# Input layer's gate functions ahead of later normalising, last input chunk in another bank, first coefficients moved, unread products in pairs

## The chip, the cores and the metric

The kernel runs on one core of a Trainium2 chip. The metric is the device time in microseconds (us) of one execution. Each kernel is given by the median of several runs; one more execution is taken with a profile.

## The reference

For x of 16 x 128 x 128 (float32), with the context and the condition as weights of both directions of a gated recurrence (`mingru`) and a block of attention and experts:

```python
def mingru(x, Wz, bz, Wh, bh):
    z = sigmoid(x @ Wz.T + bz)
    h_tilde = tanh(x @ Wh.T + bh)
    a = clip(1.0 - z, 1e-8, 1.0 - 1e-8)
    return linear_scan(a, z * h_tilde)        # h[t] = a[t] * h[t-1] + b[t]

def stack(x):                                 # forward; backward on the flipped x
    h = x
    for i in range(4):
        h_new = mingru(h, ctx[i], cond[i], ctx[i], cond[i])
        if i > 0:
            h_new = h_new + h
        h = layernorm(h_new, gamma, beta)
    return h

x = x + concat(stack(xn), flip(stack(flip(xn)))) @ fusion_W.T + fusion_b   # xn = layernorm(x)
x = x + ffn(layernorm(x))     # 16-head attention, layer norm, one of four experts per row, layer norm
```

Both gates use one weight matrix, so that one product serves sigmoid and tanh, and in the first layer both directions.

## The kernel before

The 16 tiles of x (one tile is 128 positions of 128 dims) form four chunks of 512 columns. A layer has eight steps k: chunk k // 2, direction k % 2 (forward, backward). Steps go in four windows j = 0 to 3 of one chunk each; the work of a chunk is spread over three later windows, across the border of layers (`first=-PAIRS`). Each engine has its own instruction queue, written out by hand in the same order of windows, and semaphores count the steps done.

The stages of a step: TensorE's `gate_in` (L736) multiplies a chunk by the gate weights into bank 0 or 1; ScalarE's `gates` (L1123) takes sigmoid (L1131) and tanh (L1133); GpSimd's `decay` (L462) clips; VectorE's `inflow` (L1386) and `scan` (L1394) run the recurrence; TensorE's `to_rows` (L749) transposes the scan into rows of banks 2 to 5 (`rows_bank`) and from layer 1 on adds the old h (L763); VectorE's `stats` (L1405) takes the statistics of a chunk's pair of steps; GpSimd's `layer_norm` (L473) makes its coefficients, eight short operations, of which the power (L493) is longest; the normalising is done by VectorE's `norm` (L1413, L1421) for one step in four and by ScalarE's `norm` (L1135, L1141) for the others; TensorE's `to_cols` (L767) transposes back into bank 6, and ScalarE's `affine` (L1146) writes h and raises `h_ready`.

The input x is normalised first: chunks 0 and 1 by VectorE, 2 and 3 by ScalarE's `x_norm` (L1169) with coefficients from GpSimd's `x_coefficients` (L513); TensorE's `turn_x` (L727) transposes a chunk, and ScalarE's `x_cols` (L1118) copies it out of its bank. In the first layer `gate_in` waits for that copy. `add_bias` (L503) adds the fusion bias to x, which is read after the last layer. In window 1 TensorE also transposes the fusion weights into bank 6, and ScalarE copies them (`fwT`); after window 2 ScalarE does four small preparations (L1191 to L1195).

`unread(n)` (L713) multiplies the identity by itself n times into the last quarter of bank 6 (unless told otherwise); nothing reads the result. In the profile each product is recorded as two matmuls of line L716.

ScalarE's queue in the first layer is: gates of window 0, copy of chunk 1, normalising of chunk 2, gates of window 1, copy of chunk 2, normalising of chunk 3, fusion weights, gates of window 2, copy of chunk 3, the small preparations, gates of window 3. GpSimd's is: decay 0, x-coefficients of chunks 2 and 3, decay of window 1, `add_bias(0)`, decay of window 2, `layer_norm(0, 0)`, decay of window 3, `layer_norm(0, 1)` and `(0, 2)`.

Of the kernel before, what the change touches and what calls it, by code (L numbers as in the profile page):

```python
# [43 lines left out]
ACT = mybir.ActivationFunctionType  # L44
# [33 lines left out]
def build(nc, x, ctx_w, cond, fusion_w, fusion_b, ln_gamma, ln_beta, wq, bq, wk, bk, wv, bv, wo, bo,  # L78
# [7 lines left out]
    with ExitStack() as stack:  # L86
# [176 lines left out]
        def col(r):  # L263
            return vec[:, r:r + 1]
# [108 lines left out]
        def rows_bank(k):  # L373
            return bank[2 + k % 4]

        cols_bank, b_bank = bank[6], bank[7]

        def norm_done(l, k):
# [68 lines left out]
        def _(pool):  # L447
# [14 lines left out]
            def decay(l, k, dirs=1):  # L462
                n, i = l * STEPS + k, k % 4
                wait(pool, "keep_r", n + dirs)
                wait(pool, "s_ready", n - 2)
                for d in ((k % 2,) if dirs == 1 else (0, 1)):
                    keep = slice(1, P) if d == 0 else slice(0, P - 1)
                    pool.tensor_scalar(a_buf[d][:, (k // 2) % 2, :, keep], tiles(keep_buf[:, i, :])[:, :, keep],  # L468
                                       CLAMP_HI, CLAMP_LO, ALU.min, ALU.max).then_inc(s["decay"], 1)
# [3 lines left out]
            def layer_norm(l, j):  # L473
                m = l * PAIRS + j

                def after(i):
                    pool.wait_ge(s["ln_p"], LN_LINKS * m + i)

                slot = j % PAIRS
                mean_e, mean_o = pair_st[:, slot, :, 1], pair_st[:, slot, :, 4]  # L480
                diff, v, var4, r = (ln_tmp[:, i, :] for i in range(4))
                wait(pool, "st_r", m + 1)
                pool.tensor_tensor(diff, mean_e, mean_o, ALU.subtract).then_inc(s["ln_p"], 1)
                pool.tensor_tensor(ln_sum[:, :, :], pair_st[:, slot, :, 1:3], pair_st[:, slot, :, 4:6],
                                   ALU.add).then_inc(s["ln_p"], 1)
                after(1)
                pool.tensor_tensor(var4, diff, diff, ALU.mult).then_inc(s["ln_p"], 1)
                after(2)
                pool.tensor_scalar(v, ln_sum[:, :, 1], 4.0 / P, 4.0 * EPS, ALU.mult, ALU.add).then_inc(s["ln_p"], 1)
                after(4)  # L490
                pool.tensor_tensor(v, v, var4, ALU.add).then_inc(s["ln_p"], 1)
                after(5)
                pool.tensor_tensor(r, v, minus_half[:, :], ALU.pow).then_inc(s["ln_p"], 1)  # L493
                after(6)
                if m >= PAIRS:
                    for k in (2 * j, 2 * j + 1):
                        wait(pool, *norm_done(l - 1, k))
                pool.tensor_scalar(pair_co[:, slot, 0, :], r, -2.0, 1.0, ALU.mult, ALU.mult).then_inc(s["ln_p"], 1)
                pool.tensor_tensor(pair_co[:, slot, 1, :], ln_sum[:, :, 0], r, ALU.mult).then_inc(s["ln_p"], 1)
                after(8)  # L500
                pool.sem_inc(s["coef"], 1)
# [59 lines left out]
            decay(0, 0, dirs=2)  # L561
            x_coefficients(1, slice(TPC, 3 * TPC))
            decay(0, 2, dirs=2)
            pool.wait_ge(s["fb_in"], 16)
            add_bias(0)
            decay(0, 4, dirs=2)
            layer_norm(0, 0)
            decay(0, 6, dirs=2)
            layer_norm(0, 1)
            layer_norm(0, 2)  # L570
# [138 lines left out]
        def _(pe):  # L709
            def turn(dst, src, n=P):  # L710
                return pe.transpose(dst, src, ident[0:n, 0:n])  # L711

            def unread(n, dst=bank[6]):  # L713

                for _ in range(n):
                    pe.matmul(dst[:, 3 * P:4 * P], ident[:, :], ident[:, :], start=True, stop=True)  # L716
# [10 lines left out]
            def turn_x(c):  # L727
                if c < 2:
                    pe.wait_ge(s["x_norm"], c + 1)
                else:  # L730
                    pe.wait_ge(s["x_norm_act"], c - 1)
                for t in range(TPC):
                    last = turn(rows_bank(c)[:, t * P:(t + 1) * P], n_buf[:, c, t, :])
                last.then_inc(s["x_rowsT"], 1)

            def gate_in(l, k, layer0=False):  # L736
# [11 lines left out]

            def to_rows(l, k):  # L749
                n, m = l * STEPS + k, l * PAIRS + k // 2  # L750
                if l == 0 and 0 <= k < 4:
                    pe.wait_ge(s["x_cols"], k + 1)
                wait(pe, "s_ready", n + 1)
                if m >= 2:
                    wait(pe, *norm_done(l, k - 4))
                src = h[k % 2][:, chunk_of(k)]
                for t in range(TPC):
                    dst = rows_bank(k)[:, t * P:(t + 1) * P]
                    last = pe.matmul(dst, s_buf[:, k % 4, t * P:(t + 1) * P], ident[:, :], is_transpose=True,  # L759
                                     start=True, stop=(n < STEPS))  # L760
                    if n < STEPS:
                        continue
                    last = pe.matmul(dst, src[:, t * P:(t + 1) * P], ident[:, :], is_transpose=True,  # L763
                                     start=False, stop=True)
                last.then_inc(s["rows_ready"], 1)
# [13 lines left out]
            def window(l, j, first=0, last=PAIRS, layer0=False):  # L779

                gate_in(l, 2 * j, layer0)
                if (l, j) == (0, 0):
                    unread(8)
                if layer0 and j < NG - 1:
                    turn_x(j + 1)
                if first <= j - 1 < last:
                    to_rows(l, 2 * j - 2)
                if first <= j - 3 < last:
                    to_cols(l, 2 * j - 6)
                if not layer0:  # L790
                    gate_in(l, 2 * j + 1)
                if first <= j - 1 < last:
                    to_rows(l, 2 * j - 1)
                if first <= j - 3 < last:
                    to_cols(l, 2 * j - 5)

            for j in range(PAIRS):
                window(0, j, layer0=True)
                unread((0, 2, 6, 0)[j])
                if j == 1:  # L800
                    pe.wait_ge(s["fw_in"], 16)
                    for a in range(2):
                        last = turn(bank[6][:, a * P:(a + 1) * P], fw_rows[:, a, :])
                    last.then_inc(s["prep_T"], 1)
                    pe.wait_ge(s["prep_cols"], 3)
# [290 lines left out]
        def _(act):  # L1096
# [20 lines left out]

            def x_cols(c):  # L1118
                act.wait_ge(s["x_rowsT"], c + 1)
                act.activation(xT[:, c * CHUNK:(c + 1) * CHUNK], rows_bank(c)[:, :], ACT.Identity,  # L1120
                               scale=-1.0 if c else 1.0).then_inc(s["x_cols"], 1)

            def gates(l, k, layer0=False):  # L1123
# [45 lines left out]
            def x_norm(c):  # L1169

                act.wait_ge(s["x_co_r"], 2)
                for i in range(TPC):
                    at = TPC * (c - 1) + i
                    last = act.activation(n_buf[:, c, i, :], x_rows[:, TPC * c + i, :], ACT.Identity,  # L1174
                                          scale=x_co[:, 0, at:at + 1], bias=x_co[:, 1, at:at + 1])
                last.then_inc(s["x_norm_act"], 1)

            x_cols(0)
            for j in range(PAIRS):
                window(0, j, layer0=True)  # L1180
                if j < NG - 1:
                    x_cols(j + 1)
                if j < 2:
                    x_norm(j + 2)
                if j == 1:
                    act.wait_ge(s["prep_T"], 3)
                    act.activation(fwT[:, :, :], bank[6][:, 0:2 * P].rearrange("p (a h) -> p a h", a=2),
                                   ACT.Identity).then_inc(s["prep_cols"], 1)
                if j == 2:
                    act.wait_ge(s["rw_in"], 16)  # L1190
                    act.activation(diag[:, P:P + 1], rw_s[:, :], ACT.Identity, scale=col(R_G1)).then_inc(s["prep_cols"], 1)  # L1191
                    act.activation(diag[:, P + 1:P + 2], rw_s[:, :], ACT.Identity, scale=col(R_B1LN))
                    act.wait_ge(s["prep_cols"], 4)
                    act.activation(diag[:, 0:P], ident[:, :], ACT.Identity, scale=diag[:, P:P + 1]).then_inc(s["diag_r"], 1)
                    act.activation(bv_cols[:, :], ident[:, :], ACT.Identity, scale=0.0, bias=col(R_BV)).then_inc(s["bv_c"], 1)  # L1195
            for l in range(1, LAYERS):
                for j in range(PAIRS):
                    window(l, j, first=-PAIRS)
# [563 lines left out]
```

## Time and profile before

| what | value |
|---|---|
| median of three runs | 316.57 us (316.56 to 319.41) |
| the profiled execution | 318.71 us |
| its span in the trace | 317.00 us |
| TensorE busy | 254.6 us (80%) |
| VectorE busy | 233.3 us (74%) |
| ScalarE busy | 190.3 us (60%) |
| GpSimd busy | 178.7 us (56%) |
| mean granted TensorE clock | 0.928 of 2.4 GHz |

The busy times are sums over engines that work side by side; idle time of an engine matters only where another waits for it. The first layer runs from about 10 to 35 us, layers 1 to 3 to about 120 us; attention and experts follow. Times in the rows below are counted from the start of the span.

### The profile page before, as it was taken

To read this page: it belongs to the slowest core of one execution; us is meant where nothing else is said; L and a number is where in the kernel's file an instruction comes from. 1 tells how busy PE (TensorE), PEld (TensorE's weight loads), DVE (VectorE), ACT (ScalarE), POOL (GpSimd) and SP (SyncE) were. 2 spreads that over 40 slices of the span, in tenths; PEclk is the share of its full clock that TensorE was granted. 3 is DMA by queue.
4 is the path that set the end of the run, shared out by engine and by line. 5 is a ranking of instruction groups with operands and counts; after the bars stand their busy time and mean duration, and the time that the engine had idled before them with its cause. 6 is when DMAs were issued, how large, how long until landed. Compare 5 with 4: busy or idle time off the path is not lost.

```text
span 317.0 us, 7441 instructions
## 1 busy us (share of the span) xinstructions
PE 254.6 (80%) x2399; PEld 176.4 (56%) x2399; DVE 233.3 (74%) x619; ACT 190.3 (60%) x415; POOL 178.7 (56%) x381
## 2 busy tenths in 40 slices
PE   6855678786696869985999998999899969499950
PEld 5643455455455448453555564555555858388850
DVE  5748778979879799843467579669887778638880
ACT  5366679698977898855557544756456324244410
POOL 4556756566756567846454376547223446735675
PEclk9779789799978999998999998899999998979995
DMA  4799970000000000000000000100033354547500
GB/s 138 202 330 334 336 207 0 0 2 1 1 2 1 0 2 1 0 2 0 3 2 3 2 2 0 61 12 2 19 115 108 113 142 135 158 119 193 157 25 22
DMA packets 22013, 23.38 MB, mean 74 GB/s; under 512 B 1842, under 2 KB 18639, under 8 KB 21975
## 3 DMA queue, kind: packets, MB, share of 16 engines
q1 hardware_dynamic: 20598, 19.72, 21.7%
q0 software_dynamic: 1376, 3.18, 2.8%
q8 instruction: 20, 0.33, 0.4%
q14 instruction: 19, 0.15, 0.1%
HBM read 10.80 MB, written 12.29 MB: 73 GB/s over the span
## 4 chain that ended last, share of the span: by engine, by line
PE 37%; DVE 28%; POOL 14%; issue 9%; DMA 4%; ACT 4%; DVEq 2%; SPq 1%; POOLq 1%; ACTq 0%
PE scores L889 7%; PE bank L940 6%; POOL ln_tmp L493 4%; PE bank L711 4%; DVE pair_st L1409 4%; DVE mneg L1517 3%; PE scores L746 3%; DVE early L1403 3%; DVE early L1421 2%; PE scores L759 2%; DMA late<-sorted_rows 2%; DVE h_fwd L1685 2%; PE scores L905 2%; POOL a_both L468 2%; DVE sums L1525 1%
## 5 line engine op out<-in xcount | busy, mean ns | idle before, releaser
L1517 DVE TENSOR_REDUCE mneg<-scores 128x8 bf16<-128x1024 f32 x32 | 38.9, 1219 | 28.3 <-PE scores L889 28.2
L1248 ACT ACTIVATE probs<-scores 128x1024 f32<-128x1024 f32 x32 | 33.0, 1030 | 33.2 <-PE scores L909 33.2
L1403 DVE TENSOR_TENSOR_SCAN early<-a_both,bank 128x512 f32<-128x512 f32 x32 | 38.6, 1209 | 2.2 <-issue 1.7
L468 POOL TENSOR_SCALAR a_both<-early 128x508 f32<-128x508 f32 x32 | 19.6, 612 | 27.9 <-ACT early L1131 24.3
L622 POOL DMA_INDIRECT sorted_rows<-pay,place x16 | 16.2, 1013 | 21.7 <-DVE place L1575 18.1
L759 PE MATMUL scores<-ident,early 128*128 128x128 f32 x64 | 16.2, 320 | 13.9 <-DVE early L1421 13.9
L493 POOL TENSOR_TENSOR ln_tmp<-ln_tmp,minus_half 128x8 f32<-128x8 f32 x16 | 26.4, 1648 | 1.3
L711 PE MATMUL bank<-ident,early 128*128 128x128 f32 x136 | 23.4, 301 | 3.4 <-ACT early L1174 3.3
L1391 DVE SCALAR_TENSOR_TENSOR bank<-early,scores 128x512 f32<-128x512 f32 x28 | 19.3, 689 | 9.3 <-ACT scores L1133 8.6
L1131 ACT ACTIVATE early<-scores,gate_wT 128x512 f32<-128x512 f32 x28 | 19.9, 709 | 10.4 <-PE scores L746 4.3
L1322 ACT ACTIVATE h_fwd<-scores,b_at 128x128 f32<-128x128 f32 x47 | 14.3, 365 | 17.2 <-PE scores L1045 17.1
L1060 PE MATMUL bank<-w_s,h_fwd 128*128 x152 | 21.8, 289 | 3.1 <-DVE h_fwd L1685 3.1
L1045 PE MATMUL scores<-h_bwd,w_of 128*128 128x128 f32 x152 | 22.6, 295 | 1.8 <-issue 0.6
L759 PE MATMUL bank<-ident,early 128*128 128x128 f32 x64 | 14.3, 287 | 10.9 <-ACT early L1141 9.8
L1141 ACT ACTIVATE early<-bank,pair_co 128x128 f32<-128x128 f32 x60 | 22.6, 488 | 0.0
L759 PEld LDWEIGHTS scores<-ident,early 128*128 128x128 f32 x64 | 10.2, 166 | 22.0 <-issue 21.8
L1045 PEld LDWEIGHTS scores<-h_bwd,w_of 128*128 128x128 f32 x152 | 20.0, 204 | 4.2 <-issue 4.1
L1060 PEld LDWEIGHTS bank<-w_s,h_fwd 128*128 128x128 f32 x152 | 19.6, 202 | 4.4 <-issue 4.4
L711 PEld LDWEIGHTS bank<-ident,early 128*128 128x128 f32 x136 | 17.7, 154 | 6.0 <-ACT early L1174 4.1
L889 PE MATMUL scores<-k_even,q_cols 32*128 32x512 f32 x64 | 19.2, 699 | 2.2 <-DVE mneg L1517 2.2
L759 PEld LDWEIGHTS bank<-ident,early 128*128 128x128 f32 x64 | 8.9, 146 | 21.4 <-issue 20.1
L689 POOL DMA_INDIRECT out_dram<-late x15 | 15.2, 1013 | 9.5 <-DVE late L1704 7.0
(254 smaller groups left out, 724.0 us busy)
## 6 DMA issues: line engine op xcount, KB each, us to landing
sorted_rows<-blank SPq DMA_DIRECT2D x1, 8710.0 KB, 32.9
w_of<-in_L_ffn_W_dram SPq DMA_DIRECT2D x19, 256.0 KB, 2.9
late<-sorted_rows SPq DMA_DIRECT2D x15, 130.0 KB, 2.5
x_rows<-in_x_dram SPq DMA_DIRECT2D x4, 256.0 KB, 3.1
w_s<-in_L_ffn_W_dram SPq DMA_DIRECT2D x4, 256.0 KB, 4.3
x_rows<-sorted_rows SPq DMA_DIRECT2D x4, 130.0 KB, 2.6
ctx_rows<-in_ctx_dram SPq DMA_DIRECT2D x1, 256.0 KB, 3.2
ctx_rows<-in_L_ffn_b_dram SPq DMA_DIRECT2D x1, 256.0 KB, 32.9
```

The costliest lines, as they stand in the source:

```text
L468: pool.tensor_scalar(a_buf[d][:, (k // 2) % 2, :, keep], tiles(keep_buf[:, i, :])[:, :, keep], CLAMP_HI, CLAMP_LO, ALU.min, ALU.max).then_ ...
L493: pool.tensor_tensor(r, v, minus_half[:, :], ALU.pow).then_inc(s["ln_p"], 1)
L711: return pe.transpose(dst, src, ident[0:n, 0:n])
L759: last = pe.matmul(dst, s_buf[:, k % 4, t * P:(t + 1) * P], ident[:, :], is_transpose=True, start=True, stop=(n < STEPS))
L889: last = pe.matmul(scores[:, max_at(n, h) + i, :], q_cols[rows, g % 2, at], k_own[g % 2][rows, t, :, :].rearrange("p j c -> p (j c)"), sta ...
L1045: last = pe.matmul(hidden_half(i, c), w1_of[:, i % W1_BUFS, cols], xs[:, i % 4, :], start=True, stop=True)
L1060: last = pe.matmul(dst, hidT[:, i % 2, c * P:(c + 1) * P], w2_s[:, bass.ds(at + c * P, P)], start=False, stop=(c == FC - 1))
L1131: act.activation(keep_buf[:, i, :], src, ACT.Sigmoid, bias=w[:, P + 1:P + 2], scale=-sign).then_inc(s["keep_r"], dirs)
L1141: last = act.activation(n_buf[:, k % 4, i, :], rows_bank(k)[:, i * P:(i + 1) * P], ACT.Identity, scale=pair_co[:, slot, 0, at + i:at + i + 1],
L1248: act.activation(probs[:, n % 2, :, :].rearrange("p (i h j) q -> p h i j q", i=2, j=4)[:, h], exp_banks, ACT.Exp, scale=SCALE).then_inc(s[ ...
L1403: dve.tensor_tensor_scan(out_s, a, b, 0.0, ALU.mult, ALU.add).then_inc(s["s_ready"], 1)
L1517: dve.tensor_reduce(mneg[:, n % 2, h::2, 0:4], high_banks if max_at(n, h) else low_banks, AX.X, ALU.max, negate=True).then_inc(s["mx_r"], 1)
```

## The change

`x_bank` puts the transposes of the last input chunk into bank 6 instead of bank 5, and `to_rows` of step 3 no longer waits for that chunk's copy. In the first layer ScalarE runs the gate functions of window 1 ahead of normalising chunk 2, those of window 2 ahead of normalising chunk 3, and copies chunk 3 after the small preparations; TensorE transposes chunks 2 and 3 after the scans' rows of windows 1 and 2 instead of before them. GpSimd makes the first coefficients ahead of the decay of window 2, and `add_bias(0)` comes after that decay. The six unread products after window 2 move behind the first product of window 3. In every window of layers 1 to 3 TensorE waits for one more `h_ready` and then does two unread products (even j) or six (odd j) ahead of `to_rows`.

```diff
--- before.py
+++ after.py
@@ -373,6 +373,9 @@
         def rows_bank(k):
             return bank[2 + k % 4]
 
+        def x_bank(c):
+            return bank[6] if c == NG - 1 else rows_bank(c)
+
         cols_bank, b_bank = bank[6], bank[7]
 
         def norm_done(l, k):
@@ -561,10 +564,10 @@
             decay(0, 0, dirs=2)
             x_coefficients(1, slice(TPC, 3 * TPC))
             decay(0, 2, dirs=2)
+            layer_norm(0, 0)
+            decay(0, 4, dirs=2)
             pool.wait_ge(s["fb_in"], 16)
             add_bias(0)
-            decay(0, 4, dirs=2)
-            layer_norm(0, 0)
             decay(0, 6, dirs=2)
             layer_norm(0, 1)
             layer_norm(0, 2)
@@ -730,7 +733,7 @@
                 else:
                     pe.wait_ge(s["x_norm_act"], c - 1)
                 for t in range(TPC):
-                    last = turn(rows_bank(c)[:, t * P:(t + 1) * P], n_buf[:, c, t, :])
+                    last = turn(x_bank(c)[:, t * P:(t + 1) * P], n_buf[:, c, t, :])
                 last.then_inc(s["x_rowsT"], 1)
 
             def gate_in(l, k, layer0=False):
@@ -748,7 +751,7 @@
 
             def to_rows(l, k):
                 n, m = l * STEPS + k, l * PAIRS + k // 2
-                if l == 0 and 0 <= k < 4:
+                if l == 0 and k < NG - 1:
                     pe.wait_ge(s["x_cols"], k + 1)
                 wait(pe, "s_ready", n + 1)
                 if m >= 2:
@@ -781,8 +784,12 @@
                 gate_in(l, 2 * j, layer0)
                 if (l, j) == (0, 0):
                     unread(8)
-                if layer0 and j < NG - 1:
-                    turn_x(j + 1)
+                    turn_x(1)
+                if (l, j) == (0, PAIRS - 1):
+                    unread(6)
+                if not layer0:
+                    pe.wait_ge(s["h_ready"], l * STEPS + 2 * j - 6)
+                    unread(6 if j % 2 else 2)
                 if first <= j - 1 < last:
                     to_rows(l, 2 * j - 2)
                 if first <= j - 3 < last:
@@ -791,12 +798,14 @@
                     gate_in(l, 2 * j + 1)
                 if first <= j - 1 < last:
                     to_rows(l, 2 * j - 1)
+                if layer0 and 1 <= j < NG - 1:
+                    turn_x(j + 1)
                 if first <= j - 3 < last:
                     to_cols(l, 2 * j - 5)
 
             for j in range(PAIRS):
                 window(0, j, layer0=True)
-                unread((0, 2, 6, 0)[j])
+                unread(2 if j == 1 else 0)
                 if j == 1:
                     pe.wait_ge(s["fw_in"], 16)
                     for a in range(2):
@@ -1117,7 +1126,7 @@
 
             def x_cols(c):
                 act.wait_ge(s["x_rowsT"], c + 1)
-                act.activation(xT[:, c * CHUNK:(c + 1) * CHUNK], rows_bank(c)[:, :], ACT.Identity,
+                act.activation(xT[:, c * CHUNK:(c + 1) * CHUNK], x_bank(c)[:, :], ACT.Identity,
                                scale=-1.0 if c else 1.0).then_inc(s["x_cols"], 1)
 
             def gates(l, k, layer0=False):
@@ -1178,10 +1187,10 @@
             x_cols(0)
             for j in range(PAIRS):
                 window(0, j, layer0=True)
-                if j < NG - 1:
+                if 1 <= j < NG - 1:
+                    x_norm(j + 1)
+                if j < NG - 2:
                     x_cols(j + 1)
-                if j < 2:
-                    x_norm(j + 2)
                 if j == 1:
                     act.wait_ge(s["prep_T"], 3)
                     act.activation(fwT[:, :, :], bank[6][:, 0:2 * P].rearrange("p (a h) -> p a h", a=2),
@@ -1193,6 +1202,7 @@
                     act.wait_ge(s["prep_cols"], 4)
                     act.activation(diag[:, 0:P], ident[:, :], ACT.Identity, scale=diag[:, P:P + 1]).then_inc(s["diag_r"], 1)
                     act.activation(bv_cols[:, :], ident[:, :], ACT.Identity, scale=0.0, bias=col(R_BV)).then_inc(s["bv_c"], 1)
+                    x_cols(NG - 1)
             for l in range(1, LAYERS):
                 for j in range(PAIRS):
                     window(l, j, first=-PAIRS)
```

## Rows read from the trace of the kernel before

**Rows 1.** The page, part 4: the chain that ended last, by engine

```profile
PE 37%; DVE 28%; POOL 14%; issue 9%; DMA 4%; ACT 4%; DVEq 2%; SPq 1%; POOLq 1%; ACTq 0%
```

**Rows 2.** ScalarE by time, first layer: start, us, engine, line, operation, out<-in, idle before

```profile
17.81 1.65 ACT L1174 ACTIVATE early<-x_rows,x_co 128x128 f32<-128x128 f32 x4 [2.81 <-POOLq L534]
...
21.15 1.64 ACT L1174 ACTIVATE early<-x_rows,x_co 128x128 f32<-128x128 f32 x4
...
23.05 0.39 ACT L1187 ACTIVATE fwT<-bank 128x256 f32<-128x256 f32 x1 [0.26 <-PE bank L711]
...
24.71 0.69 ACT L1131 ACTIVATE early<-scores,gate_wT 128x512 f32<-128x512 f32 x1 [1.28 <-PE scores L741]
...
26.35 0.30 ACT L1191 ACTIVATE diag<-rw_s,vec 128x1 f32<-128x1 f32 x1
...
27.01 0.40 ACT L1195 ACTIVATE bv_cols<-ident,vec 128x128 f32<-128x128 f32 x1
...
29.46 0.69 ACT L1131 ACTIVATE early<-scores,gate_wT 128x512 f32<-128x512 f32 x1 [2.05 <-issue]
...
30.62 1.51 ACT L1141 ACTIVATE early<-scores,pair_co 128x128 f32<-128x128 f32 x4
...
36.44 0.69 ACT L1131 ACTIVATE early<-scores,gate_wT 128x512 f32<-128x512 f32 x1 [0.56 <-PE scores L746]
```

**Rows 3.** TensorE by time, first layer and start of the second

```profile
19.51 1.11 PE L711 MATMUL bank<-ident,early 128*128 128x128 f32 x4 [3.27 <-ACT early L1174]
...
23.53 1.10 PE L741 MATMUL scores<-early,gate_wT 128*128 128x512 f32 x2 [0.52 <-issue]
...
27.01 1.50 PE L716 MATMUL bank<-ident 128*128 128x128 f32 x12
...
28.35 1.02 PE L741 MATMUL scores<-early,gate_wT 128*128 128x512 f32 x2
...
40.94 1.92 PE L746 MATMUL scores<-h_bwd,gate_wT 128*128 128x512 f32 x2
```

**Rows 4.** GpSimd and VectorE by time, first layer

```profile
20.12 1.30 POOL L468 TENSOR_SCALAR a_both<-early 128x508 f32<-128x508 f32 x2 [2.39 <-ACT early L1131]
...
26.87 0.21 POOL L483 TENSOR_TENSOR ln_tmp<-pair_st 128x8 f32<-128x8 f32 x1
...
29.96 0.20 POOL L499 TENSOR_TENSOR pair_co<-ln_sum,ln_tmp 128x8 f32<-128x8 f32 x1
...
20.66 0.70 DVE L1391 SCALAR_TENSOR_TENSOR bank<-early,scores 128x512 f32<-128x512 f32 x1 [3.90 <-ACT scores L1133]
```

**Rows 5.** TensorE by time: the first transpose of each odd window after it

```profile
46.27 0.30 PE L759 MATMUL scores<-ident,early 128*128 128x128 f32 x1 [1.69 <-DVE early L1421]
...
59.09 0.30 PE L759 MATMUL scores<-ident,early 128*128 128x128 f32 x1 [2.02 <-DVE early L1421]
...
73.27 0.30 PE L759 MATMUL scores<-ident,early 128*128 128x128 f32 x1 [1.91 <-DVE early L1421]
...
86.08 0.30 PE L759 MATMUL scores<-ident,early 128*128 128x128 f32 x1 [2.02 <-DVE early L1421]
...
100.26 0.30 PE L759 MATMUL scores<-ident,early 128*128 128x128 f32 x1 [2.21 <-DVE early L1421]
...
114.44 0.30 PE L759 MATMUL scores<-ident,early 128*128 128x128 f32 x1 [1.72 <-DVE early L1421]
```

**Rows 6.** One microsecond by engine: PE, PEld, DVE, ACT, POOL, granted clock, DMA

```profile
60.00:61.00 1.00, 1.00 (x6) 1.00 (x5) 0.90 (x4) 0.00 (x0) 0.66 (x3) 0.50 0.00 0
```

**Rows 7.** An even window, by time: TensorE, ScalarE, VectorE

```profile
78.48 0.30 PE L759 MATMUL bank<-ident,early 128*128 128x128 f32 x1 [0.68 <-ACT early L1141]
...
78.19 0.81 ACT L1148 ACTIVATE h_bwd<-bank,neg_beta,neg_gamma 128x512 f32<-128x512 f32 x1
...
82.03 0.78 ACT L1131 ACTIVATE early<-scores,gate_wT 128x512 f32<-128x512 f32 x1
...
80.77 0.88 DVE L1409 BATCH_NORM_STATS2 pair_st<-bank 128x6 f32<-128x128 f32 x4
```

## The prediction

> **What bounds the kernel now.** I read the engine shares first, then the chain of waits, then the timelines of the four engines over the first 120 us, which is where every edit lies. No engine holds the whole span: the chain passes from TensorE to VectorE to GpSimd [rows 1], so I ask in each stretch which wait ends last. In layers 1 to 3 the pace shows at one place. In every odd window (j = 1, 3) the first transpose waits about 2 us for a normalisation on VectorE (L1421) [rows 5]. These six rows start 12.82, 14.18, 12.81, 14.18 and 14.18 us apart. After three of them TensorE ran at half its clock: in the microsecond from 60 it is busy throughout, at 0.50 of 2.4 GHz, that is 1.2 GHz [rows 6]. Before that it had stood idle for 2.02 us and had then only turned tiles. So three of five double windows are long by 1.36 to 1.37 us, and the other two show what the same work takes at the full clock.
>
> In layer 0 the reader is to see VectorE idle 3.90 us before it can form the second inflow [rows 4]. It waits for gate functions that ScalarE runs only after four x-normalisations (17.81 to 19.46), which themselves waited for GpSimd [rows 2]. TensorE idles 3.27 us for the same four [rows 3], with the transposes of the first scans queued behind them.
>
> **Layers 1 to 3: products in pairs.** Removed: nothing. Added: a wait and 6 products in odd windows, 2 in even ones, 48 in all. Six products are recorded as twelve matmuls and take 1.50 us [rows 3], 0.25 us each at the full clock; at half the clock I take twice that.
>
> *Odd window.* At 86.08 the transpose ends an idle time of 2.02 us, so the gate product before it ended at 84.06 [rows 5]. Six products fill 84.1 to 85.6 there, 0.5 us before the transposes may start: they cost nothing as long as VectorE's normalisation is the cover. At half clock they would take 3.0 us and end at 87.1, 1.0 us late. What was 3.4 us from one product to the next (84.06 to the following gate product, which comes behind 1.3 us of transposes) becomes under 2 us. I expect the clock to stay up there: three times 1.36 us, 4.1 us gained. Bounds: 0, if the products do not hold the clock, and 4.1.
>
> *Even window.* Here the added wait is for the affine step of chunk 2j-7 on ScalarE (78.19 to 79.00), while the transposes behind it started at 78.48 [rows 7]. With 0.1 us for the hop and 0.5 us for two products they start at 79.6, 1.1 us later. Who waits? Eight transposes take 0.9 us, so they end at 80.5, and VectorE reads them at 80.77. Four more (0.4 us) and the next gate product (1.0 us), pushed along on TensorE's queue, end at 82.0, and ScalarE turns to it at 82.03 [rows 7]. The delay just fits in the slack that is there. I take 0; the bounds are 0 and 0.3 us in each of five even windows, 1.5 us (in the first window of layer 1 the affine step is long done). No gain beyond the 12.82 follows, since VectorE's scan and normalisation order then sets the pace.
>
> **Layer 0: moved work, followed through.** I move each start by the waits that are left, with 0.05 to 0.15 us for a hop between engines.
>
> 1. The product of chunk 1 ends at 16.24 as before (19.51 less 3.27 [rows 3]). The gate functions follow at 16.3 instead of after 19.46, and hold ScalarE 1.16 us (29.46 to 30.62 [rows 2]). TensorE turns the first scans into rows in the same gap. The x-normalisations still wait for GpSimd until 17.8 and stay at 17.81: moving them behind costs nothing.
> 2. VectorE's second inflow moves from 20.66 to 17.7. GpSimd's decay comes behind its x-coefficients at 17.85 and takes 1.30 us [rows 4], so the scan starts at 19.25 and the first statistics are complete at 21.2.
> 3. GpSimd then does the first coefficients, 26.87 to 30.16 before, 3.3 us [rows 4]. They end at 24.5, 5.7 us earlier. They stand ahead of the next decay, which can't start before its gate function anyway (24.1): 0.4 us of delay at most. The bias sum behind them has no reader in this stretch.
> 4. The last chunks' transposes stay where x-normalisation puts them (19.51). Then two products (0.9 us at the half clock that the 1.11 us of these four transposes shows), the fusion weights, and their copy of 0.39 us, no longer behind another 1.64 us of normalising: gate product 2 starts at 22.1 instead of 23.53 [rows 3] and its gate functions at 23.4 instead of 24.71 [rows 2].
> 5. Here the change gives something back. ScalarE now does 1.64 us of normalising and then the four small steps (26.35 to 27.41, 1.06 us [rows 2]) *before* it copies the last chunk. Gate functions end at 24.6, normalising at 26.2, small steps at 27.1; the chunk's transposes run beside these. Copy (0.6 us) and hop bring gate product 3 to 27.8 at best, against 28.35 [rows 3]. Before, it stood behind six products; now these stand behind it.
> 6. From 23.2 to 27.8 TensorE has no product, only transposes: 4.6 us, longer than the stretches before the falls in [rows 5]. I therefore put transposes and gate product 3 at half clock: product from 28.1 to 29.9 (1.92 us at that clock [rows 3]), gate functions at 30.0, 0.5 us *later* than 29.46. Normalisation ends at 32.7, affine at 33.3, the next transposes are back at the full clock, and the first gate functions of layer 1 start at 35.0 against 36.44 [rows 2]: 1.45 us gained.
> 7. The next stretch without a product is 3.4 us, from 35.3 (two products now follow the gate product) to 38.75. Before it was longer and the gate product at 40.94 ran at half clock (1.92 us [rows 3]). If it does so again the gain stays 1.45 us; if not, another 1.4 us come, 2.85 in all. As 3.4 us is just the length after which three of five windows fell, I take a value between the two: 2.0 us.
>
> The bank of the last chunk frees its old bank for the scan rows of chunk 3; that wait was never last, so nothing.
>
> *A rule weighed.* In [rows 6] TensorE is fully busy with transposes while its clock is at 0.50. The Trainium skill, page "TensorE: Matmul & The Clock Gate", section "Part 4: PE-mode transpose", says that work in transpose mode does not count as TensorE activity for the clock as other matmuls do; the row agrees. The rule speaks against step 6, where transposes fill the stretch. If the clock stayed up there, gate functions would start at 28.9, layer 0 would give 3.4 us, and the time would be 311.2 instead of 312.6.
>
> **The sum.** The profiled execution took 318.71 us (span 317.00 and 1.71 around it). 318.71 - 4.1 - 2.0 = 312.6 us. The median shown is 316.57, 2.1 us below that execution, about one and a half of the long double windows. I don't take these 2.1 us off: if the faster runs have fewer long windows, the changed kernel ends at the same place. If they are lower for another reason, it ends at 310.5.
>
> **The rivals.**
> - *The clock falls in the layers anyway*, or the median runs have no long windows to lose. Then layer 0 alone counts: 316.7 from the profiled run, 314.6 from the median. For it: where the fall comes varies between windows that look alike. Against: the stretch without a product is nearly halved. Chance 0.20.
> - *Layer 0 gives nothing*: step 6's half clock and the later third gate product also hold back the decay and coefficients of chunk pair 2. 318.71 - 4.1 = 314.6. Against: the last chunk's path regains 1 us at full clock behind it. Chance 0.09.
> - *Slower: the added wait in even windows.* If the two products run at half clock (1.0 us) and eight transposes with them (1.7 us by the doubled pace), rows end at 81.8, 1.0 us after VectorE's 80.77. Five windows, 5 us; with 1.45 us from layer 0, 322.3. It decides when rows come after 80.77, only 0.3 us after my 80.5. Against: even windows have shown no half clock of their own. Chance 0.06.
> - *More*: both doubtful stretches at full clock, and the median's 2.1 us too: 309. Chance 0.05.
>
> **How the numbers follow.** My forecast has 0.60, at 312.6, and its own range is 310.5 to 314.1 (2.1 us below by the median; 1.5 above by the even windows). The whole range, 309.8 to 315.9, takes in most of the first two rivals and leaves out the slower one, the lowest, and the top of the first, some 0.2. A measurement tells about 1% from no change: below 313.4 is faster, above 319.7 slower. Of the forecast's 0.60, 0.53 lies below 313.4; with 0.05 for "more", faster is 0.58. Slower is 0.06 and a remainder of 0.01; the same 0.35.
>
> **What would show it.** Second inflow at 17.7 and first coefficients complete at 24.5 (steps 1 to 3); gate product 3 between 27.8 and 30 and its granted clock (5, 6); the gate product now at 40.94 lasting 1.0 or 1.9 us (7); odd windows all 12.8 us apart with a clock of 1.00; even windows with statistics still at the same distance from the scan. I am wrong if the double windows stay at 14.2, or grow evenly beyond 12.8.

## The result, and the profile after

| | before | after |
|---|---|---|
| median | 316.56 us (315.39 to 319.41, 4 runs) | 312.67 us (311.92 to 313.94, 4 runs) |
| the profiled execution, its span | 318.71 us, 317.0 | 312.68 us, 311.0 |
| mean granted clock | 0.928 | 0.944 |

The ratio is 0.9896, with a 95% interval of 0.986 to 0.9932. Measured a second time, in five more rounds, it was 0.988 (0.9853 to 0.9907; 312.19 us against 316.09). Medians are of all runs; ratios leave out the runs that are more than 1.5% above the fastest of their kernel, so a ratio can be lower than the two medians would give.

The two profiled executions differ by 6.0 us, the two medians by 3.9: the profile before is of an execution 2.1 us above its median. Executions of one kernel differ by some us, and the longer ones tend to have the lower mean clock (of 23 later ones of the kernel before, that of 319.48 us had 0.925, that of 313.09 us 0.943). So below, the intervals say what a change is worth, and a profile says where the time of one execution went.

**Layers 1 to 3.** VectorE by time, after: the normalisation that opens each odd window's transposes, and the sum that follows the last layer.

```profile
44.16 1.36 DVE L1431 TENSOR_SCALAR early<-scores,pair_co 128x128 f32<-128x128 f32 x4
...
56.96 1.36 DVE L1431 TENSOR_SCALAR early<-scores,pair_co 128x128 f32<-128x128 f32 x4
...
69.76 1.36 DVE L1431 TENSOR_SCALAR early<-scores,pair_co 128x128 f32<-128x128 f32 x4
...
82.55 1.36 DVE L1431 TENSOR_SCALAR early<-scores,pair_co 128x128 f32<-128x128 f32 x4
...
95.35 1.36 DVE L1431 TENSOR_SCALAR early<-scores,pair_co 128x128 f32<-128x128 f32 x4
...
108.15 1.36 DVE L1431 TENSOR_SCALAR early<-scores,pair_co 128x128 f32<-128x128 f32 x4
...
116.28 0.69 DVE L1495 TENSOR_TENSOR x<-x_rows,scores 128x512 f32<-128x512 f32 x1 [0.30 <-PE scores L833]
```

Each double window (an even and an odd one) now takes 12.8 us, where [rows 5] had 14.18 three times. The odd window itself shows why: TensorE by time, after.

```profile
82.10 1.60 PE L719 MATMUL bank<-ident 128*128 128x128 f32 x12
...
84.06 0.30 PE L762 MATMUL scores<-ident,early 128*128 128x128 f32 x1 [0.35 <-DVE early L1431]
```

The six products run from 82.10 to 83.7, where there was an idle time of 2.02 us, and 0.35 us is left. In the stretch from 45 to 115 us (PE, PEld, DVE, ACT and POOL busy, granted clock, DMA) the clock, 0.93 before, is 1.00 after:

```profile
45.00:115.00 70.00, 61.40 (x404) 46.13 (x403) 64.32 (x155) 65.28 (x133) 45.44 (x109) 1.00 0.01 2
```

**The even window.** TensorE, ScalarE and VectorE by time, after, to be held against [rows 7].

```profile
77.04 0.71 PE L719 MATMUL bank<-ident 128*128 128x128 f32 x4 [1.25 <-ACT h_bwd L1157]
...
77.59 0.27 PE L762 MATMUL bank<-ident,early 128*128 128x128 f32 x1
...
76.18 0.81 ACT L1157 ACTIVATE h_bwd<-bank,neg_beta,neg_gamma 128x512 f32<-128x512 f32 x1
...
80.01 0.77 ACT L1140 ACTIVATE early<-scores,gate_wT 128x512 f32<-128x512 f32 x1
...
78.75 0.88 DVE L1419 BATCH_NORM_STATS2 pair_st<-bank 128x6 f32<-128x128 f32 x4
```

The products wait for the affine step (until 76.99), and the transposes start 1.4 us after it began instead of 0.3 us. VectorE's statistics and ScalarE's gate functions have no idle time noted before them: the delay is hidden, with some 0.1 us to spare (the last of the eight transposes ends at 78.62, the gate product behind them at 79.92).

**The first layer.** VectorE, GpSimd, ScalarE and TensorE by time, after, against [rows 2 to 4].

```profile
17.86 0.70 DVE L1401 SCALAR_TENSOR_TENSOR bank<-early,scores 128x512 f32<-128x512 f32 x1 [1.04 <-ACT scores L1142]
...
24.41 0.20 POOL L502 TENSOR_TENSOR pair_co<-ln_sum,ln_tmp 128x8 f32<-128x8 f32 x1
...
16.53 0.69 ACT L1140 ACTIVATE early<-scores,gate_wT 128x512 f32<-128x512 f32 x1 [1.34 <-PE scores L744]
...
23.58 0.69 ACT L1140 ACTIVATE early<-scores,gate_wT 128x512 f32<-128x512 f32 x1 [2.23 <-PE scores L744]
...
30.09 0.69 ACT L1140 ACTIVATE early<-scores,gate_wT 128x512 f32<-128x512 f32 x1 [2.28 <-issue]
...
36.68 0.69 ACT L1140 ACTIVATE early<-scores,gate_wT 128x512 f32<-128x512 f32 x1
...
27.95 2.05 PE L744 MATMUL scores<-early,gate_wT 128*128 128x512 f32 x2 [0.87 <-ACT early L1129]
29.79 2.77 PE L719 MATMUL bank<-ident 128*128 128x128 f32 x12
32.35 1.06 PE L762 MATMUL scores<-ident,early 128*128 128x128 f32 x4
...
40.39 1.48 PE L749 MATMUL scores<-h_bwd,gate_wT 128*128 128x512 f32 x2
```

The second inflow is 2.8 us earlier and the first coefficients are complete at 24.6 instead of 30.2. Then it is given back in this execution. Gate product 3 takes 2.05 us, and behind it the six products take 2.6 us (29.79 to 32.35). The transposes of the next scans start at 32.35, *later* than the 31.76 of before, and layer 1's first gate functions at 36.68 instead of 36.44. TensorE is busy here, at 1.2 GHz: one-microsecond stretches, after.

```profile
28.00:29.00 1.00, 1.00 (x2) 0.48 (x3) 1.00 (x5) 0.00 (x0) 0.00 (x0) 0.50 1.09 338
...
32.00:33.00 1.00, 1.00 (x7) 1.00 (x7) 0.11 (x1) 0.74 (x3) 0.83 (x5) 0.50 1.10 337
```

**Where the time came from.** Comparing the two profiled executions on VectorE, the normalisation that ends the first layer's part (44.77 before, 44.16 after) is 0.6 us earlier, the sum after the layers (121.07, 116.28) 4.8 us: 4.2 us in the layers. Behind them come three reductions of the attention part. VectorE by time, before and then after:

```profile
143.08 1.20 DVE L1517 TENSOR_REDUCE mneg<-scores 128x8 bf16<-128x1024 f32 x1
...
145.51 1.23 DVE L1517 TENSOR_REDUCE mneg<-scores 128x8 bf16<-128x1024 f32 x1 [1.23 <-PE scores L889]
...
151.67 1.23 DVE L1517 TENSOR_REDUCE mneg<-scores 128x8 bf16<-128x1024 f32 x1 [4.93 <-PE scores L889]
```

```profile
138.28 1.21 DVE L1527 TENSOR_REDUCE mneg<-scores 128x8 bf16<-128x1024 f32 x1
...
141.44 1.23 DVE L1527 TENSOR_REDUCE mneg<-scores 128x8 bf16<-128x1024 f32 x1 [1.96 <-PE scores L898]
...
146.51 1.23 DVE L1527 TENSOR_REDUCE mneg<-scores 128x8 bf16<-128x1024 f32 x1 [3.85 <-PE scores L898]
```

They are 4.8, 4.1 and 5.2 us earlier. Both executions have TensorE at half clock here, for about 3.4 us each, but at different work: after at 139.9 to 143.3 us, on the products that the second reduction waits for, before at 148.5 to 151.9 us, on those that the third waits for. By 156 us (150.7 after) the lead is 5.4 us, and between 274 and 298 us another 0.6 us comes, in steps of 0.1 to 0.2 us. In both executions a half-clock stretch lies at the same work there, so for this second part the cause is not shown. The change touches neither place.

### The profile page after: what moved, and what is told of

Read it like the earlier page. It is cut to its first block, busy times and chain, and to the rows that moved or that the text cites. A ratio compares the mean times of both kernels' runs of the same rounds, so it can differ in the third digit from the quotient of the medians.

```text
span 311.0 us, 7632 instructions
## 1 busy us (share of the span) xinstructions
PE 261.7 (84%) x2495; PEld 185.4 (60%) x2495; DVE 233.5 (75%) x619; ACT 190.0 (61%) x415; POOL 178.2 (57%) x381
## 3 DMA queue, kind: packets, MB, share of 16 engines
q1 hardware_dynamic: 20598, 19.72, 22.1%
## 4 chain that ended last, share of the span: by engine, by line
PE 38%; DVE 25%; POOL 13%; issue 7%; ACT 3%; DVEq 1%; DMA 1%; POOLq 1%; SPq 0%; ACTq 0%
PE scores L898 8%; PE bank L949 6%; POOL ln_tmp L496 5%; DVE pair_st L1419 4%; DVE mneg L1527 3%; DVE early L1413 3%; PE bank L714 3%; PE scores L1054 3%; PE bank L1069 2%; PE scores L914 2%; PE scores L749 2%; DVE h_fwd L1695 2%; PE scores L918 2%; DVE norm_st L1478 2%; PE bank L833 1%
## 5 line engine op out<-in xcount | busy, mean ns | idle before, releaser
L1527 DVE TENSOR_REDUCE mneg<-scores 128x8 bf16<-128x1024 f32 x32 | 38.9, 1219 | 28.0 <-PE scores L898 27.9
L719 PEld LDWEIGHTS bank<-ident 128*128 128x128 f32 x152 | 21.3, 215 | 19.7 <-ACT h_bwd L1157 16.1
L719 PE MATMUL bank<-ident 128*128 128x128 f32 x152 | 24.1, 309 | 8.3 <-ACT h_bwd L1157 6.2
L714 PE MATMUL bank<-ident,early 128*128 128x128 f32 x136 | 21.5, 283 | 4.3 <-ACT early L1183 3.7
L949 PEld LDWEIGHTS bank<-probs,v_z 128*32 128x32 f32 x512 | 13.9, 115 | 11.0 <-issue 10.8
L1252 ACT ACTIVATE mnegT<-bank,row 128x128 bf16<-128x128 f32 x64 | 18.3, 376 | 3.4 <-PE bank L935 3.1
L1314 ACT ACTIVATE h_bwd<-bank,vec 128x128 f32<-128x128 f32 x19 | 8.7, 457 | 18.7 <-PE bank L714 18.7
```

The costliest lines, as they stand in the source:

```text
L949: last = pe.matmul(bank[4][32 * i:32 * i + 32, part * P:(part + 1) * P], ones_z[:, j, :] if part else v_block(g, t, hh), probs[:, n % 2, h ...
L1527: dve.tensor_reduce(mneg[:, n % 2, h::2, 0:4], high_banks if max_at(n, h) else low_banks, AX.X, ALU.max, negate=True).then_inc(s["mx_r"], 1)
```

## The experiments

Two theories. *The clock:* the products of layers 1 to 3 hold TensorE at 2.4 GHz, and that is the gain. *The order:* the first layer's new order is, by itself, worth a good part of it.

**The parts alone, twice each.** `layer0_only` is the changed kernel without

```diff
-                if not layer0:
-                    pe.wait_ge(s["h_ready"], l * STEPS + 2 * j - 6)
-                    unread(6 if j % 2 else 2)
```

and `products_only` is the kernel before with these three lines added.

> The changed kernel without the added wait and the 48 unread products of layers 1 to 3. Theory (the products keep TensorE at 2.4 GHz, and layers 1 to 3 are where the time went): the normalisations of VectorE that end a double window stand 14.2 us apart again wherever the clock falls, 12.8 where not; with three falls as in the profile of before the time is 4.2 us above the changed kernel's 312.7, 316.9, with one 314.1. Rival (the first layer's new order brings the gain, the products only fill idle time): within 0.7 us of the changed kernel, 312.0 to 313.4.

> The kernel before with only the wait and the products of layers 1 to 3 added. Theory: five double windows of 12.8 us each, the first layer unchanged, so the changed kernel's time plus the 0.6 us that the first layer gave in the two profiles: 313.3, from 312.5 to 314.2. Rival (first layer): no gain, 316 to 317.

> The changed kernel again, on the same chip as the three kernels below, since it stood on another chip than the first four. Expected: 312.7, between 311.9 and 314. In its profile no half clock between 45 and 115 us, and 72.1 us from the VectorE normalisation that ends the first double window of layer 1 to the sum after the last layer (76.3 in the profile of before). What varies between its runs is how much of the first layer is at half clock.

> The kernel before with only the wait and the products of layers 1 to 3, again, beside the changed kernel. If the first layer's new order is worth 0.6 us or more at equal clocks: 0.5 to 1.5 us slower than the changed kernel. If it is worth nothing or less (its six products behind the third gate product stand on the path): equal or faster, 311 to 312.7. In either case no half clock between 45 and 115 us in its profile and 72.1 us as above.

> The changed kernel without the wait and products of layers 1 to 3, again, on one chip with the three below. The first time it took 312.3 us, as little as the changed kernel, though half clock stood in layers 1 to 3 of its profile. If the first layer's order is worth the 2.0 us of my prediction by itself: 2 to 3 us below the kernel before on this chip. If the first run was a lucky draw of where the clock falls: within 1 us of the kernel before.

| kernel | median, us | ratio to before, interval |
|---|---|---|
| changed kernel, second time | 312.19 | 0.988 (0.9853 to 0.9907) |
| products only | 312.25 | 0.9848 (0.9775 to 0.9922) |
| products only, second time | 312.56 | 0.983 (0.9787 to 0.9872) |
| first layer only | 312.31 (5 runs) | 0.9895 (0.9841 to 0.9948) |
| first layer only, second time | 314.42 (12 runs) | 0.996 (0.9924 to 0.9995) |

The products alone give as much as the whole change. The first layer's order alone gave 0.9895 in five runs, as the rival would have it, and 0.996 in twelve; the second is the surer, and the two intervals meet only at 0.992 to 0.995. So alone it may be worth something, 1.3 us by the second (0.4% of 316; the interval ends just short of 1), yet on top of the products nothing is seen of it. Its profiles show the falls that the products take away. VectorE by time, first layer only, second time, and the clock in its stretch from 45 us:

```profile
41.18 1.36 DVE L1428 TENSOR_SCALAR early<-scores,pair_co 128x128 f32<-128x128 f32 x4
...
54.00 1.36 DVE L1428 TENSOR_SCALAR early<-scores,pair_co 128x128 f32<-128x128 f32 x4
...
68.18 1.36 DVE L1428 TENSOR_SCALAR early<-scores,pair_co 128x128 f32<-128x128 f32 x4
...
81.01 1.36 DVE L1428 TENSOR_SCALAR early<-scores,pair_co 128x128 f32<-128x128 f32 x4
...
95.20 1.37 DVE L1428 TENSOR_SCALAR early<-scores,pair_co 128x128 f32<-128x128 f32 x4
```

```profile
45.00:115.00 70.00, 52.67 (x293) 36.13 (x291) 60.62 (x146) 60.43 (x124) 42.38 (x101) 0.93 0.01 1
```

12.82, 14.18, 12.83 and 14.19 us: as before the change. The other profile without wait and products (first layer only, first time) has one long double window. In the ten profiles of kernels with six products in odd windows the clock of this stretch is 1.00; in the four without (the kernel before, the first layer alone twice, and the next one) it is 0.93 to 0.96.

**The wait without products.** The changed kernel without the `unread` line of the three above.

> The changed kernel with the added wait on h_ready kept in every window of layers 1 to 3, and without the products. Theory: as without both, 314 to 317, and even windows show that the wait alone (0.6 us) moves nothing. Rival (the wait itself re-times the engines so that the half clock is not met, or the products are not what holds it): about the changed kernel's 312.7.

314.79 us, 0.9973 (0.9941 to 1.0005). The wait alone does not hold the clock (0.95), but costs nothing either where the clock is full: a double window of 12.8 us stands beside one of 14.17. VectorE by time, wait only:

```profile
69.16 1.36 DVE L1430 TENSOR_SCALAR early<-scores,pair_co 128x128 f32<-128x128 f32 x4
...
81.96 1.36 DVE L1430 TENSOR_SCALAR early<-scores,pair_co 128x128 f32<-128x128 f32 x4
...
96.13 1.36 DVE L1430 TENSOR_SCALAR early<-scores,pair_co 128x128 f32<-128x128 f32 x4
```

**Which products count.** The changed kernel with `unread(6)` in every window of layers 1 to 3, and with the wait and six products in odd windows only.

> The changed kernel with six products instead of two in the even windows. In the changed kernel the rows of an even window end about 0.25 us before VectorE reads them (my margin). Theory: four more products, 0.9 us, come out 0.6 to 0.9 us late, so that a double window takes 13.4 to 13.7 us instead of 12.8 and the time is 3 to 4.5 us above the changed kernel. Rival (the margin is larger, or the wait is taken up elsewhere): 12.8 us and the changed kernel's time.

> The changed kernel with the wait and products of the odd windows alone, none in the even ones. Theory (what keeps the clock is the six products in the odd windows, where TensorE waits longest; the two in even windows and their wait are hidden and not needed): 12.8 us a double window, no half clock from 45 to 115 us, the changed kernel's time within 0.7 us. Rival (the two are needed): half clock in some double windows, 1.4 us each.

Six in every window: 314.09 us (10 runs), 0.991 (0.9865 to 0.9954). VectorE by time:

```profile
55.41 1.36 DVE L1431 TENSOR_SCALAR early<-scores,pair_co 128x128 f32<-128x128 f32 x4
...
65.22 0.89 DVE L1419 BATCH_NORM_STATS2 pair_st<-bank 128x6 f32<-128x128 f32 x4 [0.71 <-PE bank L766]
...
68.78 1.36 DVE L1431 TENSOR_SCALAR early<-scores,pair_co 128x128 f32<-128x128 f32 x4
```

The statistics now wait 0.71 us for the transposes, and a double window takes 13.37 us at a clock of 1.00. It is the delay that the slower rival of the prediction named, here from more products instead of a lower clock: the price begins where my margin ended, and four more products (0.9 us) exceed it by 0.57 us. The time is 1.9 us above the changed kernel's 312.19, less than the 3 to 4.5 us expected. Odd windows only: 312.45 us, 0.986 (0.9803 to 0.9917), 12.8 us a double window, clock 1.00. The two products of even windows were not needed in this profile; they use up the margin and give nothing that the runs show.

**The first layer at the full clock.** First the six products ahead of turning the last chunk, instead of behind the gate product:

```diff
-                if (l, j) == (0, PAIRS - 1):
-                    unread(6)
...
+                if (l, j) == (0, 2):
+                    unread(6)
                 if layer0 and 1 <= j < NG - 1:
                     turn_x(j + 1)
```

> The changed kernel with its six unread products of the first layer done ahead of turning the last chunk, and none behind the third gate product. Theory (in the profile after, the six products at half clock, 2.56 us, stand on the path of the first layer, and the clock falls because only transposes precede the third gate product): that product runs at the full clock, 1.1 us instead of 2.05, the rows of the second chunk start some 2 us earlier than 32.35, and the time falls by 1 to 2 us against the changed kernel, to 310.7 to 311.7. Rival (the first layer is bound by the order of ScalarE and GpSimd, not by TensorE): within 0.5 us of the changed kernel.

TensorE by time, six ahead:

```profile
27.99 1.10 PE L744 MATMUL scores<-early,gate_wT 128*128 128x512 f32 x2 [0.87 <-ACT early L1129]
29.76 0.63 PE L762 MATMUL scores<-ident,early 128*128 128x128 f32 x4 [0.67 <-DVE early L1431]
```

Gate product 3 takes 1.10 us and the transposes start at 29.76, 2.6 us earlier, as the theory has it; the normalisation that came at 44.16 comes at 42.48. The median does not show it: 312.37 us, 0.9894 (0.9851 to 0.9937), where 310.7 to 311.7 was expected and the rival had the changed kernel's time. In this profile half clock was left at 20 to 23 and 37 to 40 us, and stood for 6.8 us in the attention part (139 to 146).

Then all holes: six products ahead of turning chunks 2 and 3 each, none behind gate product 3, and six in the first window of layer 1 (`after_filled`); the old order filled likewise (`before_filled`, with the products of layers 1 to 3, eight more ahead of turning chunk 2 and six more behind gate product 3); and the first with 12 instead of 8 products ahead of turning chunk 1 and four behind gate product 3 (`after_filled_more`).

> The changed kernel with the idle time of TensorE in the first layer filled with unread products: six ahead of turning chunk 2, six ahead of turning chunk 3, none behind the third gate product, six instead of two in the first window of layer 1. Theory (the first layer's order is worth 2 to 3 us once the clock stays up there, my step 6 and 7): no half clock after 20 us in the first layer, the normalisation of step 4 of the first layer on VectorE near 41.5 to 42.4 instead of 44.16, time 310 to 311.5. Rival (the order is bound elsewhere): 312.5.

> The kernel before with the products of layers 1 to 3 and the first layer filled likewise: eight ahead of turning chunk 2, six more behind the third gate product, six in the first window of layer 1. It has the old order at the full clock. If the new order of gate functions and coefficients is worth something by itself: slower than the filled changed kernel by 1 us or more. If the first layer is a matter of the clock alone: the same time, within 0.5 us.

> The filled changed kernel with four more products ahead of turning chunk 1 (12 instead of 8) and four behind the third gate product. In the filled kernel's profile half clock was left at 16 to 19 and at 29 to 32 us. Theory: both vanish, the VectorE normalisation of step 4 comes at 40.0 to 40.6 instead of 41.02, 1.0 to 1.5 us ahead of the old order at full clock (41.57), and the time is 309 to 310. Rival (nothing is left to gain in the first layer): 41.0 and 310.4.

| kernel | median, us | ratio to before, interval | clock, 10 to 45 us |
|---|---|---|---|
| after_filled | 310.45 | 0.9826 (0.9788 to 0.9865) | 0.90 |
| before_filled | 310.14 | 0.9797 (0.9754 to 0.984) | 1.00 |
| after_filled_more | 307.05 | 0.9732 (0.9686 to 0.9778) | 1.00 |

VectorE by time, the last normalisation of the first layer's second half, old order filled:

```profile
41.57 1.36 DVE L1428 TENSOR_SCALAR early<-scores,pair_co 128x128 f32<-128x128 f32 x4
```

and new order filled more:

```profile
40.75 1.36 DVE L1433 TENSOR_SCALAR early<-scores,pair_co 128x128 f32<-128x128 f32 x4
```

Both are at the full clock from 10 to 45 us. The old order ends there 3.2 us earlier than in the profile before (44.77), with no step moved, only products added. The new order is 0.8 us better than that, with as many products in the first layer (30), some at other places. So at equal clocks the order is worth some 0.8 us in the first layer, by one profile each, and the clock up to 3.2. `after_filled`, with half clock left at 16 to 20 and 30 to 33 us, is no faster than `before_filled`. `after_filled_more` beats the kernel before and the changed one: its interval lies wholly below that of the changed kernel. Its 307.05 us are 2 us less than expected, and not by the first layer alone: of the 1.8 us between its profile's span and that of `before_filled` (304.9, 306.7), 0.8 us stand there and 0.7 us at 188 to 191 us, where only the execution of `before_filled` had half clock.

Where half clock happens to fall can do as much as the filling. In `products_only` the first layer is that of the kernel before, with nothing added to it. VectorE by time, the same normalisation, its first profile:

```profile
41.54 1.36 DVE L1424 TENSOR_SCALAR early<-scores,pair_co 128x128 f32<-128x128 f32 x4
```

That execution met half clock only at 30 to 34 us between 10 and 45; the second profile has 43.88. So the unfilled old order shows 41.54 to 44.77 in three profiles, and the unfilled new one 41.18 to 44.63 in six (the changed kernel twice, the first layer alone twice, wait only, odd windows only). Without filling, nothing of the order is seen against this scatter. By the medians `before_filled` is 2.4 us below the second run of products only, on the same chip, but their intervals overlap.

The profile at 41.18, first layer only the second time, has the new order at the full clock through gate product 3 with no filling. TensorE by time:

```profile
26.73 1.10 PE L744 MATMUL scores<-early,gate_wT 128*128 128x512 f32 x2 [0.87 <-ACT early L1126]
27.66 1.50 PE L719 MATMUL bank<-ident 128*128 128x128 f32 x12
29.65 0.63 PE L762 MATMUL scores<-ident,early 128*128 128x128 f32 x4 [0.49 <-DVE early L1428]
```

Here the six products behind gate product 3 cost nothing, as the transposes behind them still wait 0.49 us for VectorE. In the six other profiles with this order and these six products, gate product 3 took 2.04 to 2.05 us and the six products 2.77.

## Why the prediction was right, and where it was not

The time (312.6 against 312.67), the sign and the size came out; two of its terms did not, and by luck they cancelled. The sum started from the profiled execution, 2.1 us above the median, and took nothing off for that. The changed kernel's median did end where its profile did (312.67, 312.68). My reason was that faster executions may have fewer long windows. The number does vary, from one to three of five in the four profiles without these products, but which windows the runs near the median had is not known.

- *Layers 1 to 3, 4.1 us:* right against this profile. 4.2 us between the profiles, 3.2 and 3.5 us between the medians of products only and before, double windows of 12.8 us, clock 1.00, the same in the changed kernel's second profile (72.1 us from 43.26 to the sum after the layers). The wait without the products and the products without the first layer's change both show that it is the products.
- *Even windows, 0 us:* right, with a margin as small as worked out; six products there cost 0.57 us a double window.
- *Layer 0, steps 1 to 5:* right within 0.7 us. Gate functions at 16.53 (16.3 was said), inflow 17.86 (17.7), coefficients 24.6 (24.5), gate functions of window 2 at 23.58 (23.4), gate product 3 at 27.95 (28.1). In step 4 two misses cancelled: I had half clock at the transposes from 19.5 and none at gate product 2, but it came at 20.7, so that product started 0.65 us early (21.45 against 22.1) and took 2.05 us instead of 1.1.
- *Step 6:* failed. I had half clock end soon after gate product 3, with the six products back at the full clock. It lasted from about 27 to 34 us, the six products, to which I gave no time on the path, took 2.6 us there, and layer 1's first gate functions came 0.24 us later than before, not 1.45 us earlier. With step 7 (gate product at 40.39 in 1.48 us, between my two cases) layer 0 gave 0.6 us between the profiles, not 2.0. The changed kernel's second profile has gate product 3 and the six products at half clock too (2.05 and 2.77 us), but about 1 us earlier, as gate product 2 took 1.10 us there; layer 1's first gate functions are at 35.23, 1.2 us earlier than before, and layer 0 gives 1.5 us (43.26). By the products alone against the whole change, no gain from it can be told at all.
- *The 3.4 us that I gave the first layer if its clock stayed up* are the right size against that one profile: 3.6 us in the profile at 41.18, where the clock did stay up through gate product 3 and half clock came at 35 to 39 us. But they compare the new order at full clock with an old one partly at half clock, so they are mostly the clock's: against the old order filled (41.57) it is 0.4 us there, and 0.8 us with both filled.
- *Behind the layers, 0 us:* missed, by 1.2 us in this profile. Half of that comes where half clock fell on other work in the attention part; for the other half, in the expert part, the cause stays open. That made good most of what step 6 lost; with layer 0 as it went and nothing behind, the sum would have been about 314.
- *The rule weighed.* From 23.3 to 27.9 us after, TensorE turned twelve tiles, stood idle for 1.87 and 0.87 us, did no product, and was at half clock from 27.2 us on; with six products in that stretch (six ahead) it was at full clock. The Trainium skill, page "TensorE: Matmul & The Clock Gate", section "Part 4: PE-mode transpose", says that work in transpose mode does not count as TensorE being busy in the same way. This pair of traces agrees, and by that rule the transposes speak for the half clock of step 6, not against it, as I wrote. But the six products also filled idle time, so the pair does not tell transposes and idle time apart. And the first layer alone, the second time, passed 4.4 us without a product (22.3 to 26.7 us) at the full clock.

Of the rivals, "layer 0 gives nothing" came nearest to what happened between the first two profiles, with a time 2 us better than the 314.6 I gave it, as 0.6 us came from the first layer after all and 1.2 us from behind the layers.

What stays open: why the first layer alone was 0.9895 the first time and 0.996 the second. Where half clock falls differs between executions, and five runs may be too few; this was not tried further. What decides whether the clock falls in a given execution is open too. That the two products in even windows never matter is likewise shown for one profile and six runs only.

## What to carry to other kernels

Before pricing a new order, ask at which clock the old one ran, and in more than one profile: most of what a reordering seemed to save in the first layer the old order had too, with unread products (41.57) or in a luckier execution (41.54). Put such products where the engine waits anyway and ahead of the work that must be fast; between a product and the work that others wait for they are a risk. Six of them take 1.6 us at the full clock, hidden in idle time (82.10), and 2.6 us at half clock on the path (29.79). Two small terms that cancel make a right time; compare marker instructions of both traces stretch by stretch before believing a sum.

## What was not expected of the hardware

With products in the gaps up to 120 us (`after_filled_more`) the granted clock was 1.00 from 10 to 115 us and the whole kernel 2.7% faster than before, though TensorE does some 90 products up to there that nobody reads. And a single early filling was not enough: with the hole ahead of gate product 3 closed, that product was fast in the profile, half clock still stood at 20 to 23 and 37 to 40 us, and the median did not move.
